# Dense scores and stairs as three small products in separate row groups

## The edit

The stationary matrix shrinks from four 128 x 128 pieces to one, whose rows are in three groups: 48 rows for the 16-row halves of the scores (at partition 0), 24 for the 8-row halves (at 64) and 24 for the stairs (at 96). The scores are two products that accumulate in one bank, the stairs are one. A tile has two versions of the small rows, one for each of its chunks, and is filled by seven transfers in place of two. Scores have a ring of two banks, stairs a bank of their own. In a step the order on TensorE is stairs of the chunk before, large part of the scores of the chunk after, small part of this chunk, then `acc`.

```diff
--- before.py
+++ after.py
@@ -1,6 +1,7 @@
 import concourse.bass as bass
 from concourse import mybir
 from contextlib import ExitStack
+import functools
 
 F32 = mybir.dt.float32
 BF16 = mybir.dt.bfloat16
@@ -20,6 +21,8 @@
 NK = 64
 TOPK = 16
 LANES = 2 * H
+MANY_AT, FEW_AT, RANK_AT = 0, 64, 96
+PARTS_OF_TILE = 7
 EPS = 1e-5
 LOW = -3.0e38
 
@@ -108,9 +111,12 @@
             yield key + (t, "stair", STAIR_AT[TOP[k]]), "X"
     elif key[0] == "dense":
         n = k
-        if n < NB * CHUNKS:
-            yield ("L", n), "L"
-            yield ("D", n), "L"
+        if n == 0:
+            yield ("L", 0), "L"
+        if n + 1 < NB * CHUNKS:
+            yield ("L", n + 1), "L"
+        if 1 <= n <= NB * CHUNKS:
+            yield ("D", n - 1), "D"
         if n - 3 > 0 and (n - 3) % NCHUNK == 0:
             yield ("kv", (n - 3) // NCHUNK - 1), "X"
 
@@ -149,7 +155,7 @@
 
 class Banks:
 
-    RINGS = {"X": ["X0", "X1"], "L": ["L0", "L1", "L2"], "S0": ["S0"], "S1": ["S1"]}
+    RINGS = {"X": ["X0", "X1"], "L": ["L0", "L1"], "D": ["D0"], "S0": ["S0"], "S1": ["S1"]}
 
     def __init__(self, banks, full_sem, free_sem):
         self.banks, self.full_sem, self.free_sem = banks, full_sem, free_sem
@@ -271,16 +277,16 @@
         picked = sb("picked", [P, DH, NC])
 
         ident16 = sb("ident16", [P, P], BF16)
-        spread = sb("spread", [P, 4, P], BF16)
+        spread = sb("spread", [P, P], BF16)
         logs = sb("logs", [P, DH, 2, NK])
         rest = sb("rest", [P, DH, P])
         hots = [sb(f"hots{i}", [P, 2 * NK, TOPK], BF16) for i in range(HOTS)]
         stage = sb("stage", [P, 4, DH, P], BF16)
-        tile = sb("tile", [P, TILES, T], BF16)
+        tile = sb("tile", [P, TILES, 2, T], BF16)
         dprob = [sb(f"dprob{i}", [P, T]) for i in range(3)]
         kvT = sb("kvT", [P, T])
         w["causal"], causal16 = kvT[:, 0:P], sb("causal16", [P, P], BF16)
-        w["spread"] = prob[:, 0, 0, :]
+        w["spread"] = prob[:, 0, 0, 0:P]
         dkv = sb("dkv", [P, NT, 2 * D])
         block_rows = sb("block_rows", [P, RING, GROUP, 2 * D])
 
@@ -293,7 +299,7 @@
         kept = nc.dram_tensor("kept", (NB, P, NT, H // 2, 2, 2, D), F32, kind="Internal").ap()
         split = nc.dram_tensor("split", (2, 4, DH, P, T), BF16, kind="Internal").ap()
 
-        names = ["X0", "X1", "L0", "L1", "L2", "S0", "S1"]
+        names = ["X0", "X1", "L0", "L1", "D0", "S0", "S1"]
         banks = {n: ctx.enter_context(nc.psum_tensor(n, [P, 512], F32)) for n in names[:5]}
         both = ctx.enter_context(nc.psum_tensor("S", [P, 2, 512], F32))
         banks["S0"], banks["S1"] = both[:, 0, :], both[:, 1, :]
@@ -389,8 +395,16 @@
                     sp.wait_ge(stairs_out, 16 * NT * (b + 1))
                 if u >= TILES:
                     at.wait_full(sp, "D", 2 * (u - TILES) + 1)
-                for lo, row in ((0, q % 4 * 16), (NK, NK + q // 4 * 16)):
-                    sp.dma_start(tile[lo:lo + NK, u % TILES, :], split[b % 2, :, hd, row:row + 16, :]).then_inc(tile_in[u % TILES], 16)
+                put = functools.partial(load_part, u, split[b % 2, :, hd, :, :])
+                few, many = q % 4 * 16, NK + q // 4 * 16
+                put(MANY_AT, 3 * 16, 0, slice(0, 3), many, 16)
+                for r in range(2):
+                    put(FEW_AT, 3 * 8, r, slice(0, 3), few + 8 * r, 8)
+                    put(RANK_AT, 8, r, 3, few + 8 * r, 8)
+                    put(RANK_AT + 8, 16, r, 3, many, 16)
+
+            def load_part(u, src, lo, rows, r, part, row, count):
+                sp.dma_start(tile[lo:lo + rows, u % TILES, r, :], src[part, row:row + count, :]).then_inc(tile_in[u % TILES], 16)
 
             def load_pair(b, part, n):
                 q, p = PAIR_AT[b, part, n]
@@ -669,14 +683,28 @@
                         last.then_inc(at.full(*key, "stair", hd), 1)
                     yield from s.end()
 
+            def many(n):
+
+                u = n // 2
+                if n % 2 == 0:
+                    pe.wait_ge(tile_in[u % TILES], 16 * PARTS_OF_TILE * (u // TILES + 1))
+                mm(at.bank("L", n)[:, :], spread[MANY_AT:MANY_AT + 48, :], tile[MANY_AT:MANY_AT + 48, u % TILES, 0, :], start=True, stop=False)
+
             def dense():
                 for n in range(NB * CHUNKS + 4):
+                    if n == 0:
+                        at.wait_room(pe, "L", 0)
+                        many(0)
+                    if 0 < n <= NB * CHUNKS:
+                        at.wait_room(pe, "D", n - 1)
+                        mm(at.bank("D", n - 1)[:, :], spread[RANK_AT:RANK_AT + 24, :], tile[RANK_AT:RANK_AT + 24, (n - 1) // 2 % TILES, (n - 1) % 2, :],
+                           start=True, stop=True).then_inc(at.full("D", n - 1), 1)
+                    if n + 1 < NB * CHUNKS:
+                        at.wait_room(pe, "L", n + 1)
+                        many(n + 1)
                     if n < NB * CHUNKS:
-                        u = n // 2
-                        if n % 2 == 0:
-                            pe.wait_ge(tile_in[u % TILES], 32 * (u // TILES + 1))
-                        at.wait_room(pe, "L", n)
-                        mm(at.bank("L", n)[:, :], spread[:, n % 2, :], tile[:, u % TILES, :], start=True, stop=True).then_inc(at.full("L", n), 1)
+                        mm(at.bank("L", n)[:, :], spread[FEW_AT:FEW_AT + 24, :], tile[FEW_AT:FEW_AT + 24, n // 2 % TILES, n % 2, :],
+                           start=False, stop=True).then_inc(at.full("L", n), 1)
                     v = n - 2
                     for v in ([] if v % NCHUNK == 0 else [v - 1, v] if v % NCHUNK == 1 else [v]):
                         if not 0 <= v < NB * CHUNKS:
@@ -689,9 +717,6 @@
                         at.wait_free(pe, "D", v)
                         mm(acc[:, :], block_rows[:, k % RING, j, :], dprob[v % 3][:, :],
                            start=(v % NCHUNK == 0), stop=(v % NCHUNK == NCHUNK - 1)).then_inc(block_used, 1)
-                    if n < NB * CHUNKS:
-                        at.wait_room(pe, "D", n)
-                        mm(at.bank("D", n)[:, :], spread[:, 2 + n % 2, :], tile[:, n // 2 % TILES, :], start=True, stop=True).then_inc(at.full("D", n), 1)
                     if n - 3 > 0 and (n - 3) % NCHUNK == 0:
                         head = (n - 3) // NCHUNK - 1
                         pe.wait_ge(acc_free, head + 1)
@@ -1209,7 +1234,7 @@
             mark(V.tensor_copy(key_at[:, :, :], over(w["iota"][:, :], TOPK)))
             for hd in range(DH):
                 mark(V.tensor_scalar(worth[:, hd, 1, :], w["iota"][:, 0:TOPK], -1.0, float(TOPK), ALU.mult, ALU.add))
-            n = mark(V.tensor_copy(spread[:, :, :].rearrange("p k n -> p (k n)"), w["spread"]))
+            n = mark(V.tensor_copy(spread[:, :], w["spread"]))
             wait(n)
             play(front=front, top=top, back=back, dense=dense, gather=gather)
 
@@ -1239,20 +1264,18 @@
     for s in range(2):
         for h in range(H):
             keys[2 * s + h // 4, (h % 4) * 32:(h % 4 + 1) * 32, h % 4, :] = pk[s, :, h, :].T
-    spread = np.zeros((2, 4, 16, 2, 2, 16, 8), f)
-    for u in range(2):
-        for n in range(16):
-            if n // 8 == u:
-                spread[0, 0:3, n, 0, u, :, n % 8] = 1
-                spread[0, 3, n, 1, u, :, n % 8] = 1
-            spread[1, 0:3, n, 0, u, n, :] = 1
-            spread[1, 3, n, 1, u, n, :] = 1
+    spread = np.zeros((P, 16, 8), f)
+    for n in range(16):
+        spread[[MANY_AT + n, MANY_AT + 16 + n, MANY_AT + 32 + n, RANK_AT + 8 + n], n, :] = 1
+    for n in range(8):
+        for r in (FEW_AT + n, FEW_AT + 8 + n, FEW_AT + 16 + n, RANK_AT + n):
+            spread[r, :, n] = 1
     table = np.concatenate([a["L0_ffn_keys_table"], a["L0_ffn_values_table"]], axis=1)
     dense = table[:DH * NK * NK].reshape(DH, 4, 16, 4, 2, 8, 2 * D).transpose(0, 1, 3, 4, 2, 5, 6).reshape(DH * NK * NK, 2 * D)
     d = {
         "x": a["x"].view(np.uint32).reshape(NB, NT, P).transpose(0, 2, 1), "adj": a["mask_BSS_b0_1"], "rel": a["fside_BSS_rel_dist"],
         "embed": np.concatenate([a["L0_tok_atom_embed"], a["L0_tok_neighbor_embed"]], axis=1),
-        "table": table, "dense": dense, "spread": spread.reshape(P, 4 * P),
+        "table": table, "dense": dense, "spread": spread.reshape(P, P),
         "ident": np.eye(P, dtype=f), "noteye": (1 - np.eye(P)).astype(f),
         "causal": np.triu(np.full((P, P), LOW, f), 1),
         "iota": rep(np.arange(NK, dtype=f)), "head_base": rep(np.repeat(np.arange(H, dtype=f) * NK * NK, TOPK)),
```

## What the kernel has to compute

```python
q = (x @ Wq_pk).reshape(b, n, P, HEADS, DIM_KEY).transpose(2, 0, 1, 3, 4)
sim = jnp.einsum('pbnhd,pkhd->pbnhk', q, pk_keys)
scores, idx = jax.lax.top_k(sim, PK_TOPK)
index = (idx[0][..., :, None] + idx[1][..., None, :] * NUM_KEYS).reshape(b, n, HEADS, 256)
score = (scores[0][..., :, None] + scores[1][..., None, :]).reshape(b, n, HEADS, 256)
final_scores, pk_idx = jax.lax.top_k(score, FINAL_TOPK)
kv_scores = jax.nn.softmax(final_scores, axis=-1)
k = jnp.einsum('bnhk,bnhkd->bnhd', kv_scores, keys_table[ind])
v = jnp.einsum('bnhk,bnhkd->bnhd', kv_scores, values_table[ind])
```

## Baseline

| What | Value |
|---|---|
| Time, median of three | 3121.96 us |
| Profiled execution, time and span | 3128.84 us, 3126.7 us |
| TensorE busy (records of products) | 2398.2 us, 77% |
| VectorE busy | 2572.4 us, 82% |
| ScalarE busy | 1978.2 us, 63% |
| GpSimd busy | 2092.2 us, 67% |
| TensorE waited at L for VectorE's `dprob` | 254.4 us in 199 waits |
| ScalarE waited for L of TensorE | 290.2 us in 232 waits |
| VectorE waited for D of TensorE | 134.0 us in 137 waits |
| TensorE busy, 2900 to 3000 us and 3000 to 3060 us | 89.55 us, 59.47 us |
| GpSimd busy in the same stretches | 32.49 us, 0.00 us |
| Granted TensorE clock, mean | 0.90 of full speed |

### Its profile

One profiled execution on the slowest core, in us unless ns is written; L12 is line 12 of the kernel. 1 busy time (PEld: TensorE's weight loads), 2 busy tenths in 40 slices (PEclk: granted clock), 3 DMA queues, 4 the chain that ended last, 5 costly groups with the idle time before them and its releaser, 6 DMA issues.

```text
span 3126.7 us, 44368 instructions
## 1 busy us (share of the span) xinstructions
PE 2398.2 (77%) x10655; PEld 1214.6 (39%) x10848; DVE 2572.4 (82%) x9185; ACT 1978.2 (63%) x5169; POOL 2092.2 (67%) x2084
## 2 busy tenths in 40 slices
PE   4544477787878887788878888778877877788897
PEld 2323233344433444344433444334443433344444
DVE  2799599978889798989989889897989899985442
ACT  1234455667756776567765677567765676778764
POOL 1177777777777777677766777677776777777400
PEclk7655789999999999899999999899998999999998
DMA  2022434443443443344443443334433444444331
GB/s 67 30 62 62 119 98 120 119 122 114 117 123 111 132 124 99 110 113 135 116 121 102 122 119 109 112 108 132 126 103 86 120 125 121 123 125 134 107 95 35
DMA packets 440337, 337.48 MB, mean 108 GB/s; under 512 B 184401, under 2 KB 402193, under 8 KB 440081
## 3 DMA queue, kind: packets, MB, share of 16 engines
q1 hardware_dynamic: 372176, 197.46, 22.1%
q0 software_dynamic: 66560, 136.45, 15.7%
q10 hardware_dynamic: 1344, 0.72, 0.1%
HBM read 299.84 MB, written 34.60 MB: 107 GB/s over the span
## 4 chain that ended last, share of the span: by engine, by line
PE 28%; DVE 26%; POOL 22%; issue 14%; ACT 9%; DMA 1%; SPq 0%; DVEq 0%; ACTq 0%; POOLq 0%; another core or an unknown queue 0%
POOL rows L484 22%; PE acc L690 10%; DVE dprob L1191 5%; ACT turned L898 3%; PE L L679 3%; DVE kvo L1202 3%; DVE besti L1059 2%; PE L L694 2%; PE X L494 2%; DVE bestf L1171 2%; DVE hots L1159 2%; ACT dprob L874 2%; PE S L501 2%; PE X L652 2%; DVE sim L1064 1%
## 5 line engine op out<-in xcount | busy, mean ns | idle before, releaser
L484 POOL DMA_INDIRECT rows<-in_table,idx x2048 | 2061.4, 1007 | 813.3 <-issue 612.1
L690 PE MATMUL acc<-dprob,block_rows 128*128 128x512 f32 x2048 | 1116.2, 631 | 63.4 <-DVE dprob L1191 36.1
L1191 DVE SCALAR_TENSOR_TENSOR dprob<-L,dprob 128x512 f32<-128x512 f32 x1024 | 698.3, 683 | 276.9 <-PE L L694 134.0
L874 ACT ACTIVATE dprob<-L 128x512 f32<-128x512 f32 x1024 | 616.0, 602 | 357.2 <-PE L L679 290.2
L898 ACT ACTIVATE turned<-rows,wgt 128x128 f32<-128x128 f32 x2048 | 706.6, 497 | 57.5 <-DMA rows<-in_table,idx 39.9
L679 PE MATMUL L<-tile,spread 128*128 128x512 bf16 x896 | 359.1, 401 | 256.9 <-DVE dprob L1191 254.4
L690 PEld LDWEIGHTS acc<-dprob,block_rows 128*128 128x128 f32 x2048 | 409.0, 203 | 95.2 <-issue 46.2
L694 PE MATMUL L<-tile,spread 128*128 128x512 bf16 x959 | 384.2, 401 | 37.6 <-ACT dprob L874 27.7
L679 PEld LDWEIGHTS L<-tile,spread 128*128 128x128 bf16 x1024 | 103.6, 101 | 557.5 <-DVE dprob L1191 301.0
L1202 DVE TENSOR_REDUCE kvo<-turned 128x128 f32<-128x2048 f32 x128 | 291.6, 2278 | 28.2 <-ACT turned L898 28.0
L717 ACT ACTIVATE wide<-X 128x512 f32<-128x512 f32 (+3 forms) x352 | 165.1, 469 | 151.1 <-PE X L494 122.4
(11 more groups left out here) (143 smaller groups left out, 2940.5 us busy)
## 6 DMA issues: line engine op xcount, KB each, us to landing
block_rows<-in_dense SPq DMA_DIRECT2D x256, 256.0 KB
tile<-split SPq DMA_DIRECT2D x1024, 64.0 KB
rows<-in_table,idx POOLq DMA_INDIRECT x2048
kvp<-kept SPq DMA_DIRECT2D x32, 512.0 KB
split<-stage SPq DMA_DIRECT2D x32, 384.0 KB
rel<-in_rel SPq DMA_DIRECT2D x8, 1024.0 KB, 6.3
kept<-kvo SPq DMA_DIRECT2D x128, 64.0 KB
kept<-dkv SPq DMA_DIRECT2D x64, 128.0 KB
```

Source lines behind the costliest of these rows:

```text
L484: pool.indirect_dma_start(rows[:, G % SLOTS, s, :], None, d["table"], bass.IndirectOffsetOnAxis(idx[b % 2][:, t, k:k + 1], 0)).then_inc(ro ...
L690: mm(acc[:, :], block_rows[:, k % RING, j, :], dprob[v % 3][:, :], start=(v % NCHUNK == 0), stop=(v % NCHUNK == NCHUNK - 1)).then_inc(bloc ...
L874: fn(dprob[n % 3][:, :], at.bank("L", n)[:, :], ACT.Exp).then_inc(at.free("L", n), 1)
L1191: V.scalar_tensor_tensor(mine[:, :], at.bank("D", v)[:, :], float(TOPK) + 0.5, mine[:, :], ALU.is_gt, ALU.mult).then_inc(at.free("D", v), 1)
```

## A guess before measuring

Several engines bound the body nearly at once, GpSimd alone needing 2677 us, with TensorE the limit in roughly 185 us behind the last gather. 3122 - 45 + 30 = 3107 us, with 8 chances in 10 for 3045 to 3195 us.

## Measured

The kernel now needs 21.7% more time.

The changed kernel takes 3805.07 us (median; 3780.52 to 3807.93), against 3122.51 us for the kernel before beside it: a ratio of 1.2174, with a 95% interval of 1.212 to 1.2228. The prediction was 3107 us.

A forecast was written before the change was run, and what follows sets the result against it.

The forecast's parts named there:

- the three products side by side in 0.3 us: TensorE, each chunk: three small products take 0.3 us against 0.42; about 120 us saved, 35 counting in body, 10 in tail.
- the two heads' 64-row scores: TensorE, kernel before: fp32 scores took 0.64 us to the next product against 0.86 one after another, so row groups overlap.
- the single stairs bank and the stairs issued a step later: VectorE's window per chunk shrinks from about 3.0 to 2.2 us, its long reductions stall TensorE more often; 20 us added.
- seven loads per tile in place of two: SyncE: loads take about 3.8 of a tile's 6.1 us, with a lead of three tiles; 10 us added.
- The way to the slow side: Stairs unable to run ahead, crowded SyncE: 0.1 us per chunk beyond the saving, about 3200 us; slower by over 0.3%: 0.39.
- much of TensorE's time in the body is not on the path: Body: only TensorE-bound stretches count, about 35 us of the saving; the body cannot gain more than about 94 us.

## Review

### Why the prediction was wrong

**Main cause.** The change made the kernel 683 us slower (3805 us against 3122 us) because it puts products of different heights next to each other on TensorE: 24 rows, 48 rows, 24 rows, then 128 for the accumulation. With the same three products, banks, order and loads, but all at 128 rows, the kernel took 3246.6 us: 558 of the 683 us are the heights. The dense work of a chunk took TensorE 1.28 us before, 2.00 us after, and 1.50 us with equal heights. By the estimate below, somewhat less than half of the 558 us is this longer work at the full clock; the rest is time at the lower clock, which TensorE was granted for 846 us more than with equal heights.

**What failed: the three products side by side in 0.3 us.** The prediction took 0.3 us for the three small products in separate row groups, against 0.42 us for the two they replace, a gain of 0.12 us on a chunk. It put nothing for going from one height to another, and nothing for the clock. The three took 0.95 us (starts at 3614.84, 3615.15 and 3615.47 us, `acc` at 3615.79), and the accumulation pair behind them 1.05 us instead of 0.86. Separate row groups were not enough: with the 48-row product cut to 32 rows, all three of one height, they started within 0.01 us. A product of 48 rows behaved as one of another height than the 24-row ones, and those two kinds never overlapped. That kernel shows what would have been had: three products and the accumulation in 1.38 us, still more than the old 1.28 us, for the way to the full height and back is paid in each chunk. By the kernel before with only its scores product cut to 64 rows, that price is 0.10 us each way and 0.10 us on the fp32 pair behind it; that cut alone took the kernel from 3118 us to 3224 us. In the changed kernel a weight load behind a change of height starts only with its own product, where at full height it ran 0.22 us ahead; its 0.09 us is about the price of a change, though no run tested that this is where it goes.

**How the rows were misread.** The prediction rested on the two heads' 64-row scores in the trace before, 256 columns in 0.64 us to the next product where one after another would be 0.86, and did not ask what the remainder over 0.43 was. The same trace has the other widths (start, duration; the stairs product ahead, the two heads, the product behind):

```profile
3006.59 0.38 PE L694 MATMUL L<-tile,spread 128*128 128x512 bf16 x1
3006.90 0.49 PE L501 MATMUL S<-kP,qP 64*128 64x128 f32 x4
3007.33 0.28 PE L503 MATMUL S<-causal,ident 128*128 128x128 bf16 x2
```

```profile
3014.40 0.38 PE L694 MATMUL L<-tile,spread 128*128 128x512 bf16 x1
3014.71 0.70 PE L501 MATMUL S<-kP,qP 64*128 64x256 f32 x4
3015.34 0.29 PE L503 MATMUL S<-causal,ident 128*128 128x128 bf16 x2
```

```profile
3031.99 0.38 PE L694 MATMUL L<-tile,spread 128*128 128x512 bf16 x1
3032.30 1.13 PE L501 MATMUL S<-kP,qP 64*128 64x512 f32 x4
3033.36 0.28 PE L503 MATMUL S<-causal,ident 128*128 128x128 bf16 x2
```

To the next product it is 0.43, 0.63 and 1.06 us for 128, 256 and 512 columns. One head alone is 0.21, 0.43 and 0.86 us, in proportion to the 0.86 us of the `acc` product of 512 columns. The difference is 0.20 to 0.22 us whatever the width: the two heads do run together, and on top lies a fixed cost. One width could not show that, three do. The way in shows it too: the heads start 0.31 us after the full-height product of 512 columns ahead of them, where a full-height neighbour starts 0.21 us after it. Heights of 64 beside 64 said nothing of 48 beside 24 either.

In the Trainium skill, the page "TensorEngine Tiling (Array Packing)", section Tiling Modes, says that changing the tiling mode, and not just the tile, drains TensorE, and lists 128, 64 and 32 rows as modes. The runs agree in what they show: each change of height cost 0.10 us, and products of 48 and 24 rows did not overlap. The Trainium skill's "TensorE: Matmul & The Clock Gate", Part 3, gives about 4 ns from one start to the next for small products packed in distinct row groups. With the 48-row product cut to 32 rows, the starts agree within the 0.01 us that the timeline shows.

**The terms that were added.** For the single stairs bank and the stairs issued a step later the prediction took 20 us; the direction was right and the size was off, 78 us at equal heights (3236.4 us against 3158.4 us). For seven loads per tile in place of two it took 10 us, and about 10 us were measured at equal heights (3246.6 us against 3236.4 us), hardly above the noise. Where all products have full height nothing overlaps, and the third one alone cost 39 us (3158.4 us against 3119.7 us); the prediction had no such term, as it took the three to run side by side.

**The way to the slow side** that the prediction named was 3200 us, by stairs that can't run ahead and crowded SyncE. Together these cost about 88 us, and do not explain 3805 us.

**Slack took up only part.** The prediction was right that much of TensorE's time in the body is not on the path: with a third full-height product added to the kernel before, 218 us more of it cost only 39 us, though there the mean granted clock also rose, from 0.90 to 0.918. Of the 0.72 us that the change added to each chunk, slack took up less than half even at the full clock. Where both kernels ran at it (nine stretches of 16 chunks), a chunk took 2.31 us before and 2.74 after. TensorE's wait for VectorE ahead of the dense products fell from 254.4 us to 101.4 us, and GpSimd, at 2677 us of gathers and gaps once nearly the limit, waited 751.0 us for scaled rows instead of 93.7.

**What stays open.** The mean granted clock fell from 0.899 to 0.818, and was 0.917 with equal heights. With two levels, 1.0 and 0.5 of full speed, that is 2 x (1 - 0.818) x 3804 = 1385 us at the lower level against 539 us (2 x (1 - 0.917) x 3246). As a chunk's dense work takes 3.61 us there against 2.00, those 846 us more would be about 470 us at the full clock; so up to some 375 of the 558 us may be delivered by the clock and not by the 0.50 us per chunk directly.

The traces narrow this. Cut both runs into stretches of 16 chunks, by the starts of VectorE's 1024 multiplications of `dprob`. In 14 of these neither kernel spent more than 2% at the lower level, and there a chunk took 2.74 us in the changed kernel and 2.50 with equal heights: 0.18 us more in the ten stretches of the body, 0.38 in the four of the tail. The tail, the same 64 chunks in the changed kernel and with equal heights (TensorE busy, weight loads, VectorE, ScalarE and GpSimd busy, granted clock, DMA share, GB/s):

```profile
3556.00:3724.00 168.00, 166.41 (x660) 64.49 (x659) 60.93 (x98) 92.24 (x232) 0.00 (x0) 1.00 0.24 68
```

```profile
3029.00:3173.00 144.00, 137.56 (x649) 67.50 (x660) 61.23 (x98) 91.42 (x233) 0.00 (x0) 1.00 0.28 78
```

Over 1024 chunks that is an estimate of 200 to 250 us at the full clock, and 310 to 360 of the 558 us by the lower clock. No run held the clock while changing the heights, so the split is not measured, and why less clock was granted stays open. Both parts vanish together when the heights are made equal.

### What to carry to other kernels

By these runs, small products in separate row groups of TensorE overlap only when they are of one height class (24 beside 32 rows, 64 beside 64, but not 48 beside 24). Packing them pays when the run of such products is long against the 0.1 us at each of its ends; full-height products in between gave the gain back here (1.38 us a chunk against 1.28 us for two full-height products). A full-height product that multiplies by zeros was cheaper than a small one that changes the height (0.21 us against 0.31). Compare the granted clock before and after as well, for it can carry as much of a loss as the longer work does. When a short row is used to price an overlap, read it at two or three sizes, so that a fixed cost shows as one.

### What the runs showed of the hardware that was not expected

- A product of 48 rows and one of 24 in separate row groups do not overlap (starts 0.32 us apart); 32 and 24 do (0.01 us).
- A change of height between neighbouring products costs 0.10 us at the full clock and about as much at the lower one (starts 0.53 to 0.54 us apart there, where full-height products start 0.43 us apart). The fp32 accumulation pair behind a change takes 0.96 us instead of 0.86 before a full-height neighbour, 1.05 us before a small one.
- The granted clock was lower in every kernel with small dense products: 0.818 with mixed heights, 0.860 with one small height, 0.880 with one half-height product, against 0.899 for the kernel before and 0.917 to 0.918 for the three kernels with three full-height products. In the widest case TensorE was not idle for longer. The stretches from 500 to 600 us of the changed kernel and of the kernel with all products at 128 rows (columns as above):

```profile
500.00:600.00 100.00, 94.96 (x227) 30.70 (x226) 65.17 (x232) 41.06 (x102) 51.84 (x55) 0.62 0.32 83
```

```profile
500.00:600.00 100.00, 81.92 (x333) 38.14 (x338) 95.97 (x375) 61.28 (x157) 76.56 (x77) 0.98 0.44 119
```

The records of the changed kernel cover 95 of 100 us at a granted clock of 0.62, those of the other 82 of 100 us at 0.98. Of four such pairs this one differs most; from 1000 to 1100 us it is 86 us at 0.75 against 89 us at 0.98. A record is longer at the lower clock, so the busy time does not compare work. Why the first is granted less is not shown by these runs.
